# Four layers in one program: the last two layers in slots between the second layer's chunks

**Profiler page.** One profiled execution on the slowest core, in us unless ns is written; L12 is line 12 of the kernel. 1 busy time (PEld: TensorE's weight loads), 2 busy tenths in 40 slices (PEclk: granted clock), 3 DMA queues, 4 the chain that ended last, 5 costly groups with the idle time before them and its releaser, 6 DMA issues. The chain is left out here.

```text
span 1752.6 us, 26248 instructions
## 1 busy us (share of the span) xinstructions
PE 1561.5 (89%) x10849; PEld 810.5 (46%) x10870; DVE 688.7 (39%) x1365; ACT 501.7 (29%) x818; POOL 647.9 (37%) x522
## 2 busy tenths in 40 slices
PE   3889997999999999999499999999997778777774
PEld 2445443545555454544254444444443444444442
DVE  2432223323434342121122222222221488888886
ACT  1323110211311111111033222222221365555554
POOL 1432322323233333334033343334332255555554
PEclk9999998999999999999799999999999898989986
DMA  9441403323040504110501101110101311111000
GB/s 233 116 118 57 110 25 96 74 70 98 25 120 18 141 20 146 31 56 1 162 1 56 56 1 56 56 53 4 56 25 35 70 40 51 52 50 50 22 32 36
DMA packets 124869, 110.48 MB, mean 63 GB/s; under 512 B 52912, under 2 KB 93488, under 8 KB 124759
## 3 DMA queue, kind: packets, MB, share of 16 engines
q1 hardware_dynamic: 113447, 105.91, 20.9%
q10 hardware_dynamic: 11312, 3.00, 0.8%
HBM read 72.14 MB, written 35.34 MB: 61 GB/s over the span
## 5 line engine op out<-in xcount | busy, mean ns | idle before, releaser
L695 POOL TENSOR_TENSOR hidden_low<-hidden,hidden_high 128x512 f16<-128x512 f32 x128 | 159.3, 1244 | 514.8 <-DVE hidden_high L950 514.8
L632 ACT ACTIVATE hidden<-hidden_bank,b 128x512 f32<-128x512 f32 x128 | 88.0, 687 | 595.0 <-PE hidden_bank L989 595.0
L711 POOL TENSOR_TENSOR hidden_low<-hidden,hidden_high 128x512 f16<-128x512 f32 (+1 forms) x88 | 103.6, 1178 | 345.1 <-ACT hidden_high L648 345.1
L987 PE MATMUL hidden_bank<-condT_high,w_high 128*128 128x512 f16 x512 | 198.0, 387 | 9.7 <-DVE w_low L755 5.3
L950 DVE CAST hidden_high<-hidden 128x512 f16<-128x512 f32 x128 | 67.1, 524 | 337.2 <-ACT hidden L632 337.2
L988 PE MATMUL hidden_bank<-condT_low,w_high 128*128 128x512 f16 x512 | 198.0, 387 | 0.0
L989 PE MATMUL hidden_bank<-condT_high,w_low 128*128 128x512 f16 x512 | 197.6, 386 | 0.0
L987 PE MATMUL out_bank<-w_high,hidden_high 128*128 128x512 f16 x512 | 194.1, 379 | 0.0
L988 PE MATMUL out_bank<-w_low,hidden_high 128*128 128x512 f16 x512 | 194.0, 379 | 0.0
L989 PE MATMUL out_bank<-w_high,hidden_low 128*128 128x512 f16 x512 | 194.0, 379 | 0.0
L966 DVE SCALAR_TENSOR_TENSOR hidden<-hidden_bank,oct_scales,b_rows 128x512 f32<-128x512 f32 (+1 forms) x88 | 66.0, 750 | 284.6 <-PE hidden_bank L1162 281.4
(11 more groups left out here) (287 smaller groups left out, 2781.5 us busy)
## 6 DMA issues: line engine op xcount, KB each, us to landing
x_between<-x SPq DMA_DIRECT2D x16, 1024.0 KB, 4.3
x<-x_between SPq DMA_DIRECT2D x8, 1024.0 KB, 5.2
t_x<-x_between SPq DMA_DIRECT2D x32, 256.0 KB, 2.7
out<-t_y SPq DMA_DIRECT2D x32, 256.0 KB, 2.0
x<-in_x SPq DMA_DIRECT2D x7, 1024.0 KB, 5.4
x_shifted_high<-x_padded_high SPq DMA_DIRECT2D x32, 130.0 KB, 2.5
x_shifted_low<-x_padded_low SPq DMA_DIRECT2D x32, 130.0 KB, 3.1
x_shifted_high<-x_padded_high SPq DMA_DIRECT2D x32, 129.8 KB, 3.1
```

The source lines that it names most:

```text
L632: nc.scalar.activation(h32[:, f % 2, :], hid_bank[f % 2][:, :], ACT.Gelu_apprx_tanh, bias=h.b1[:, f:f + 1], scale=1.0 / WS).then_inc(s_act ...
L695: nc.gpsimd.tensor_tensor(hid[1][:, f % 3, :], h32[:, f % 2, :], hid[0][:, f % 3, :], ALU.subtract).then_inc(s_hl0, 1)
L711: nc.gpsimd.tensor_tensor(hid[1][0:r, f % 3, :], h32[0:r, f % 2, :], hid[0][0:r, f % 3, :], ALU.subtract).then_inc(s_hl1, 1)
L987: nc.tensor.matmul(out_ap, left[0], right[0], start=start and k == 0, stop=False)
```

**Timings so far.**

| | before |
|---|---|
| median of 3 runs | 1755.63 us (1754.89 to 1759.76) |
| profiled execution's own time | 1754.53 us |
| its span | 1752.6 us |
| TensorE matmul busy | 1561.5 us (89%) |
| VectorE busy | 688.7 us (39%) |
| ScalarE busy | 501.7 us (29%) |
| GpSimd busy | 647.9 us (37%) |
| mean granted clock of TensorE | 0.957 |

**Task.**

```python
x = x + L0_ffn(L0_cond(x))   # 9-tap grouped convolution; 512 -> 2048 -> 512, gelu
x = x + L1_ffn(L1_cond(x))   # per-batch 32x32 mix of channels; gate and up 512 -> 1360, silu(gate) * up, down 1360 -> 512
x = x + L2_ffn(L2_cond(x))   # per-batch mix; base 512 -> 512 plus LoRA of 8 experts of rank 16, weighted by a router's softmax
x = x + L3_ffn(L3_cond(x))   # per-batch mix; 8-bit quantised gate and up 512 -> 256, silu, clip, quantised down 256 -> 512
...
# L3_ffn
qg, sg = dynamic_quant(x_bf16, inv_gate); qu, su = dynamic_quant(x_bf16, inv_up)   # scale = max|row| / 127, round
inter = clip(silu(gate_out) * up_out, -10, 10).astype(bfloat16)
qi, si = dynamic_quant(inter, inv_inter)
out = quant_gemm(qi, si, w_down, s_wdown)
```

**Modification.**

`front_layers` and `tail_layers` become one function, `layers`. The first layer stays as it was, but for small moves at its start (the first splits come earlier, the convolution sums of the first group alternate between areas, some loads are issued later). After it, one list of slots runs: a round of 15 slots belongs to one group. In its slots 0 to 10 are the 11 chunks of the second layer; the other slots of a round have none. The hidden values of all 11 chunks are kept, and the second layer's down product of tile t runs as a whole in slots 11 to 14. The third layer of the same group follows from slot 13 on, and the fourth from slot 25 on, so that they fall between the chunks of the next group, at the places that the tables give. The whole list has 144 slots. The four output banks become two alternating output banks, a turn bank and a gate/up bank; the quantised steps have one buffer in place of two. The condition of the third layer is now made as in the second (tile by tile, one bias add on VectorE, high part on ScalarE, low part on GpSimd), and the third layer's base bias is added to x by GpSimd and no longer by a matmul with ones. The third and fourth layers' large weights are loaded during the first layer's seventh group, and nine small rows of constants after its end, into the room of the first layer's weights.

```diff
-COND_AT = {0: (6, 8, 10, 12), 1: (5, 6, 7, 8)}
+COND_AT = (6, 8, 10, 12)
...
+SECOND = F0C * L0G
+NS = F1C + GT
+MIX1_AT = (5, 7, 9, 10)
+DOWN1_AT = (11, 12, 13, 14)
+MIX2_AT = (13, 14, 15, 16)
+SMALL_AT = (17, 18)
+ROUTE_AT = 18
+BASE_AT = (20, 21, 24, 25)
+PLUS_AT = (20, 21, 22, 24)
+LORAT_AT = 23
+LORA_AT = (23, 23, 24, 25)
+COND3_AT = (25, 27, 30, 34)
+ROUNDS_END = NS * (GROUPS - 1) + COND3_AT[-1] + 5
...
+        @block.scalar      # before its first slot
+            act.wait_ge(s_oread, GT * L0G)
+            act.wait_ge(s_late, 16 * NLATE)
+            act.wait_ge(s_stage, 16 * NSTAGE)
+            for slot in range(ROUNDS_END):
+                second(slot)
...
+        @block.tensor
+            for slot in range(ROUNDS_END):
+                g, f = divmod(slot, NS)
+                chunked = g < GROUPS and f < F1C
+                m = F1C * g + f
+                for k in (due(slot, LORAT_AT),):
+                    if k is not None:
+                        lora_turn(k)
+                if chunked:
+                    pe.wait_ge(s_cl, MIX[1, g, GT - 1] + 1)
+                    wait(pe, s_silu, m)
+                    hidden(hid_bank[0], h.gate, g, f).then_inc(s_gate, 1)
+                for k, t in due_tiles(slot, [at + 2 for at in COND3_AT]):
+                    turn(GT * k + t)
+                for k, t in due_tiles(slot, [at + 4 for at in COND3_AT]):
+                    turn_inter(GT * k + t)
+                for k, t in due_tiles(slot, COND3_AT):
+                    cond3(k, t)
+                for at, layer, k, t in MIXES:
+                    if at == slot:
+                        mixed(MIX[layer, k, t], layer, k, t, SECOND + slot)
+                if chunked:
+                    wait(pe, s_h32, m)
+                    hidden(hid_bank[1], h.up, g, f).then_inc(s_up, 1)
+                for k, t in due_tiles(slot, DOWN1_AT):
+                    down1(k, t)
+                for k, t in due_tiles(slot, [at + 2 for at in COND3_AT]):
+                    gate_up(GT * k + t)
+                for k, t in due_tiles(slot, [at + 4 for at in COND3_AT]):
+                    down3(GT * k + t)
+                for k, u in due_tiles(slot, SMALL_AT):
+                    small(k, u)
+                for k, t in due_tiles(slot, BASE_AT):
+                    base(k, t)
+                for k, t in due_tiles(slot, LORA_AT):
+                    lora(k, t)
+                prep(SECOND + slot)
```

More of the change, by code:

```diff
@@ L109, with allocate @@
 L0G, L1G = GROUPS, 2 * GROUPS
-COND_AT = {0: (6, 8, 10, 12), 1: (5, 6, 7, 8)}
+COND_AT = (6, 8, 10, 12)
 SPLIT_AT = 3
-def allocate(nc, tail):
+BUFFER = (0, 2, 3, 1)
+def allocate(nc, hold):
     h = Held()
     def sb(name, shape, dt):
-        return tail.enter_context(nc.sbuf_tensor(name, shape, dt))
+        return hold.enter_context(nc.sbuf_tensor(name, shape, dt))
     h.identf = sb("identf", [P, P], F32)
     h.identb = sb("identb", [P, P], BF16)
[L123 to L169, removed]
@@ new lines, in allocate @@
+    start = nc.sbuf_base
+    first = Room(nc, start)
+    h.w1 = [first.take(f"w1_{s}", [P, KD, F0], F16) for s in ("high", "low")]
+    h.w2 = [first.take(f"w2_{s}", [P, F0C, D], F16) for s in ("high", "low")]
+    second = Room(nc, start)
+    h.base = [second.take(f"base_{s}", [P, KD, D + SM], F16) for s in ("high", "low")]
+    h.loraB = [second.take(f"lora_b_{s}", [P, D], F16) for s in ("high", "low")]
+    h.base_b = second.take("base_b_rows", [P, D], F32)
+    h.router_b = second.take("router_b_rows", [P, NR], F32)
@@ new lines, in allocate @@
+    h.hid1 = [second.take(f"hidden1_{s}", [P, F1C, GR], F16) for s in ("high", "low")]
+    h.cT2 = [second.take(f"condT2_{s}", [P, KD, GR], F16) for s in ("high", "low")]
+    both = Room(nc, max(first.at, second.at))
+    h.conv = both.take("conv_steps", [SHIFTS * C, TAPS // SHIFTS, 2, C], F16)
+    h.b1 = both.take("b1", [P, F0C], F32)
+    h.b2 = both.take("b2_rows", [P, D], F32)
+    h.gate = both.take("oct_gate", [P, KD, F1], F16)
+    h.up = both.take("oct_up", [P, KD, F1], F16)
+    h.down = both.take("oct_down", [P, F1C, D], F16)
@@ new lines, in allocate @@
+    h.tern = both.take("oct_scales", [P, 3], F32)
+    h.xb = [both.take(f"x{b}", [P, GT, D], F32) for b in range(2)]
+    h.xs = [both.take(f"x_{s}", [P, GT, XW], F16) for s in ("high", "low")]
+    h.mixt = [both.take(f"mix_block_{s}", [P, 2, GT, P], F16) for s in ("high", "low")]
+    h.rowb = both.take("row_bias", [P, 2, GR], F32)
+    h.cT = [both.take(f"condT_{s}", [P, 2, KD, GR], F16) for s in ("high", "low")]
+    h.c32 = both.take("cond32", [P, 2, GR], F32)
+    h.h32 = both.take("hidden32", [P, 2, GR], F32)
@@ new lines, in allocate @@
+    first = Room(nc, both.at)
+    second = Room(nc, both.at)
+    h.hid = [first.take(f"hidden_{s}", [P, 3, GR], F16) for s in ("high", "low")]
+    h.x3 = [first.take(f"x_shifted_{s}", [SHIFTS * C, 2, JB, XW], F16) for s in ("high", "low")]
+    h.mix2 = [second.take(f"mix2_{s}", [P, GT, P], F16) for s in ("high", "low")]
+    h.mix3 = [second.take(f"mix3_{s}", [P, GT, P], F16) for s in ("high", "low")]
+    h.rowb2 = second.take("row_bias2", [P, GR], F32)
+    h.xb += [second.take(f"x{b}", [P, GT, D], F32) for b in range(2, 4)]
@@ L170, in allocate @@
+    at = max(first.at, second.at)
     a0 = Room(nc, at)
@@ new lines, in allocate @@
+    h.stage_B = e0.take("stage_B", [P, KD, P], F32)
+    h.emap = e0.take("expert_map_rows", [P, NR], I32)
+    h.emapf = e0.take("expert_map_f", [P, NR], F32)
+    f0 = Room(nc, at)
+    h.ys = [f0.take(f"y_{s}", [P, 2, D], F16) for s in ("high", "low")]
+    h.logit = f0.take("logit", [P, GT, NR], F32)
+    h.ltop = f0.take("logit_top", [P, GT], F32)
+    h.lexp = f0.take("logit_exp", [P, GT, NR], F32)
+    h.top8 = f0.take("top8", [P, GT, NE], F32)
+    h.rest = f0.take("rest", [P, GT, NR], F32)
@@ L246, in fills_before, with layers @@
     return sum(s < slot for s in FILL_AT.values())
-def front_layers(nc, a, h):
+def layers(nc, a, h, out):
     with ExitStack() as ctx:
@@ new lines, in rows2, with rows3 @@
+            def rows2(k):
+                if k > 0:
+                    sp.wait_ge(s_cread, MIX[2, k - 1, GT - 1] + 1)
+                else:
+                    sp.wait_ge(s_zero, 3)
+                sp.dma_start(h.rowb2[:, :], h.bias[2].rearrange("(g r) -> g r", r=GR)[k].partition_broadcast(P)
+                             ).then_inc(s_rowb2, 16)
+                matrices(2, k, h.mix2, s_mix2)
+            def rows3(k):
+                wait(sp, s_amm, GT * k)
+                matrices(3, k, h.mix3, s_mix3)
@@ L360, in shift_tile, with load1 @@
+            def load1(g):
+                b = BUFFER[g % GT]
+                wait(sp, s_yout[b], 16 * GT * (g // GT))
+                sp.dma_start(xb[b][:, :, :], rows(h.x, g)).then_inc(s_xg[b], 16)
             def shift_tile(n, t):
@@ new lines, in _ @@
+            rows2(0)
+            for slot in range(ROUNDS_END):
+                g, s = divmod(slot, NS)
+                for k, t in due_tiles(slot, [at + 4 for at in COND3_AT]):
+                    sp.wait_ge(s_fin, GT * k + t + 1)
+                    b = BUFFER[k % GT]
+                    sp.dma_start(rows(out.rearrange("b c d -> (b c) d"), k)[:, t, :], xb[b][:, t, :]).then_inc(s_yout[b], 16)
+                if s == 2 and 0 < g < GROUPS:
+                    rows2(g)
+                if s == 3 and g + 2 < GROUPS:
+                    rows1(g + 2)
+                if s == 5 and 0 < g <= GROUPS:
+                    rows3(g - 1)
+                if s == 9 and GT <= g + 2 < GROUPS:
+                    load1(g + 2)
@@ L492, in _ @@
+            for b in range(GT):
+                sp.wait_ge(s_yout[b], 16 * GT * (GROUPS // GT))
         @block.scalar
@@ L598, in prep, with split @@
                                   WS).then_inc(s_high, 1)
-                elif slot == 149:
+                elif slot == LATE_AT["B"]:
                     full(act, "B")
                     nc.scalar.mul(h.loraB[0][:, :], aux[:, 0:D], WS).then_inc(s_high, 1)
+            def split(m, layer, g, t):
+                b = BUFFER[g % GT]
+                if layer == 1:
+                    act.wait_ge(s_xg[b], 16 * (g // GT + 1))
+                else:
+                    act.wait_ge(s_oread, OUT[1, g, t] + 1)
+                act.wait_ge(s_cmm, m - 3)
+                nc.scalar.copy(xs[0][:, m % GT, PAD:PAD + D], xb[b][:, t, :]).then_inc(s_xh, 1)
@@ new lines, in mixed, with y_split @@
+            def mixed(m, layer, g, t):
+                act.wait_ge(s_cread, m + 1)
+                nc.scalar.copy(chunk(cT[0], g, t) if layer == 1 else chunk2(h.cT2[0], t), by_chunk(c32[:, m % 2, :])
+                               ).then_inc(s_ch, 1)
+            def y_split(k, t):
+                w = GT * k + t
+                act.wait_ge(s_oread, OUT[2, k, t] + 1)
+                wait(act, s_amm, w - 1)
+                nc.scalar.copy(h.ys[0][:, w % 2, :], xb[BUFFER[k % GT]][:, t, :]).then_inc(s_yh, 1)
```

(231 more changed lines are left out.)

1157 lines of the change are left out of this document (381 added, 776 removed).

**After the run.** Run time went up by 1.4%.

| | before | after |
|---|---|---|
| median | 1757.45 us (4 runs) | 1783.37 us (1776.08 to 1787.20, 4 runs) |
| ratio | | 1.014, 95% interval 1.011 to 1.017 |
| profiled execution's own time, span | 1754.53, 1752.6 us | 1787.2, 1785.4 us |
| TensorE busy | 1561.5 us | 1567.0 us |
| VectorE, ScalarE, GpSimd busy | 688.7, 501.7, 647.9 us | 652.0, 530.5, 738.7 us |

What follows compares the result with a forecast made beforehand. The prediction took TensorE to bound the joined stretch and summed 104 - 35 - 32 + 15 + 12 + 3 = 67 us gained, so 1688 us, with 1635 to 1740 us in 8 of 10 cases.

Steps and rivals of the forecast that it cites:

- TensorE would bound the joined stretch: Second layer and tail side by side: VectorE needs about 316 + 110 us, well under the stretch's length, so TensorE should bound.
- 104 us of idle time in the tail: Last two layers, 404 us from near 1349 with TensorE busy about 300: some 104 us idle, counted as removed.
- 4 us of waiting a round, 32 us in all: Joined rounds: in-order queues leave an estimated 4 us of waiting in each of eight rounds, 32 us put back.
- 35 us of idle time for the last group alone: End of the kernel: the last group goes through both last layers alone, about 35 us of idle time put back.
- 15 us from a higher clock: Tail: granted clock, 0.92 there against 1.00 in the second layer, should rise; 15 us gained.
- 12 us from earlier weights: After the first layer: the 21.7 us wait for late weights shrinks to about 10 us, 12 us gained.
- 3 us from the start: Start of the kernel: the reordered start may give 3 us.
- The strongest way to the other side: Same hand-overs stall TensorE inside the slots, 13 us a group for eight groups, drain 50 us: near 1765 us.
- the 0.09 that was given to slower: Whole kernel: the chance the prediction gave to the change making it slower, 0.09.

**Why the prediction was wrong.**

The prediction said that the last two layers, which left TensorE idle for part of their 404 us, would fit between the second layer's chunks, and gave 1688 us; the kernel took 1783.37 us, against 1757.45 before.

The main cause of the measured outcome is the order of the lists in the rounds (a round is the stretch of 15 slots in which one group's second layer runs beside the last two layers of the group before). TensorE comes to the fourth layer's first product one slot after the split of y into high and low parts, its input, while the split stands at the end of ScalarE's and GpSimd's lists for its slot; and it comes to the turn of the quantised tile q one slot after q's step, which ends a chain over three engines. So TensorE waits, with ready matmuls of the second layer behind the wait in its own list. In a steady round it stood idle 11.7 us of 105.4, and from 1000 to 1500 us the granted clock was 0.95. With the split of y moved one slot ahead and the down product put before the turns, and no work added or taken away, the round took 92.6 us, the idle time from 1000 to 1500 us fell from 55.7 to 16.3 us, the clock was 1.00, and the kernel took 1701.87 us, 81 us less. That is 3.3% below the kernel before (1761.10 us beside it). It is close to the forecast partly by luck: the rounds' idle time was then 24 us, less than the 32 us that were forecast, but 64 us stayed after the last chunk, where 35 us were forecast. Of the 12.8 us a round, about 8.7 us are idle time (11.7 less 3.0, which is 16.3 us in 500); for the other 4 us TensorE was busy longer with the same matmuls, at the lower mean clock.

Point by point:

- *TensorE would bound the joined stretch, since VectorE's work fits.* The fit was right (236 us of 500), but it was the wrong question. No engine was full after the change, TensorE with 444 us and GpSimd with 269 us of 500 included. What counts for a kernel of in-order lists is when a list reaches a step, and that the shares of busy time don't show.
- *104 us of idle time in the tail are removed.* It was 116 us: the count of 300 us of TensorE work began 13 us before the tail did. A slip that happened to bring the forecast 12 us nearer to the measured time.
- *4 us of waiting a round, 32 us in all, are put back.* This is the main step that failed. It was 73 us, 11.7 us in a steady round. The estimate had no row behind it, and the old tail's rate, some 10 us of idle time a group (66.7 us in 300, at 44.4 us a group), was at hand. Large matmuls only hide a chain where the list puts them ahead of the wait.
- *35 us of idle time for the last group alone.* After the last chunk it was 72 us. With the last group's two layers left out (1707.05 us), 39 us remained, so that by difference the last group's own share is about 33 us, as forecast, though the forecast gave no row for it; the fourth layer of the group before, which also runs after the last chunk, was forgotten. This is a second term that failed, by 37 us, nearly as much as the rounds' 41. No run shortened the end by order, so how much time it is worth is not shown.
- *15 us from a higher clock.* Nothing: the granted clock's mean went from 0.957 to 0.943 and TensorE's busy time from 1561.5 to 1567.0 us. With the split moved and the down product put first, the mean was 0.958 and the busy time 1542.3 us: with less idle time in the rounds, TensorE's busy time fell by 25 us.
- *12 us from earlier weights, 3 us from the start.* The one wait between the layers went from 21.7 to 15.9 us, 6 us. The first layer ended 11 us later (854 against 843 us), not 3 us earlier; 3 us of it are idle time (TensorE's waits for shifted rows of the convolution went from 22.1 to 29.6 us, other waits got shorter), and 8 us are longer busy time for the same number of matmuls, at a mean clock of 0.98 in place of 0.99. This was not tried by itself, and its cause is open.
- The terms as measured, 116 - 73 - 72 + 0 + 6 - 11, give -34 us; the span grew by 32.8 us.
- *The strongest way to the other side* was named with the right mechanism: the same hand-overs inside the slots, 13 us a group and a drain of 50 us, near 1765 us. (With the forecast's other terms left as they were, these two give about 1775 us.) It fell under the 0.09 that was given to slower. Nothing in the trace of before spoke for 4 us a round rather than 10, so that 0.09 was too little.

The Trainium skill, "Perfetto Trace Analysis", section Optimization Strategy, says that a kernel whose most-contended engine changes over time may be improved by interleaving the regimes. Here the change as first ordered made the kernel 1.4% slower and, with two steps moved, 3.3% faster. The same page, section Tensor Engine Instruction, says that VectorE, ScalarE and GpSimd take their instructions strictly in order and that TensorE can only pull weight loads ahead of matmuls; the traces agree, in that the down product's 22 ready matmuls stood behind 4.4 us of waits; with its place in the list changed alone, the kernel took 30 us less (1753.61 us).

Still open is how far the end could be shortened, 147 to 156 us after the last chunk at a granted clock of 0.71 to 0.72 in the changed kernel and in the three that moved steps; no other order for the last group was tried.

**What to carry to other kernels.**

When two phases are interleaved to fill the idle time of an engine, price the hand-overs at the old phase's rate until a place in the lists is found where the producer has finished and ready work stands ahead of the wait; then count, for each consumer, what else its producer's list holds in the slot just before. Look at the wait rows of the new kernel by name: moving a producer one slot ahead, and ready work in front of the wait, changes no work and was worth 81 us here. And count the drain in full: everything that is still under way after the last large work, not only the last group.

**What the runs showed of the hardware that was not expected.**

After two waits of 2.2 us with eight small matmuls between them, the granted clock read 0.52 in the 3.3 us that followed, near the lower of its two levels, with matmuls of 512 columns 0.43 us apart instead of 0.21. A round of 105.4 us had a mean clock of 0.95; with the split of y moved ahead and the down product put first, the waits were down to 3.0 us a round and the clock was 1.00, and a round got about 4 us shorter than the idle time alone explains. In the Trainium skill, "TensorE: Matmul & The Clock Gate", section Part 1, the clock gate that follows TensorE's activity has two levels, 1.2 and 2.4 GHz; the spacings of 0.43 and 0.21 us agree with that.
